# Stage preparation moved into the stages before it, and one rounding moved to ScalarE, in a six-stage transformer kernel

### Which function is being tuned?

```python
# L0_xattn: cross-attention with rotary positions (softmax(QK)V, 16 heads of 16, 375 context rows)
# L0_ffn: quantised feed-forward
def weight_quant(w):
    scale = 1.0 / jnp.clip(jnp.mean(jnp.abs(w)), 1e-05)
    return jnp.clip(jnp.round(w * scale), -1, 1) / scale
h = bit_linear(x, w1)                       # 256 -> 1024
h = depthwise_conv1d(h.transpose(0, 2, 1), conv_w, conv_b)   # 3 taps
return bit_linear(jax.nn.silu(h), w2)       # 1024 -> 256
# L1_attn: causal self-attention, 16 heads of 16
# L1_xattn: cross-attention with relative positions, 16 heads of 64
q = _heads(x @ Wq)
dist = jnp.clip(jnp.arange(TEXT)[None, :] - jnp.arange(nq)[:, None], -MAXREL, MAXREL) + MAXREL
sim = einsum('bihd,bjhd->bhij', q, k) * SCALE
sim = sim + jnp.einsum('bihd,ijd->bhij', q, rel_k[dist]) * SCALE
# L1_ffn: feed-forward with weights alpha * sign(w); x and the hidden values stay exact
```

### What was edited?

Three things are moved. (1) The weights of l0ff are prepared during the rotary cross-attention: sums of absolute values in 8 pieces on ScalarE, one matmul for the total, rounding in 24 VectorE steps of 128x512, and the 24 tap diagonals on GpSimd. (2) The first batch of l1xa is begun in the causal stage, once that stage has finished x of batch 0: the turning of x, q's projection and the relative keys run in slots 6 to 10, and the results go to memory; l1xa starts by reading q and the skewed products back. (3) In l1ff the second bfloat16 part of x is rounded by ScalarE in place of GpSimd.

```diff
@@ causal_attention, tensor @@
+            def next_turn_x():
+                pe.wait_ge(norm.x_ready, 1)
+                out = begin(("next x",))
+                for c in range(EC):
+                    last = nc.tensor.transpose(out[:, c * S:(c + 1) * S], x[:, 0, c * P:(c + 1) * P], ident[:S, :S])
+                last.then_inc(raw, 1)
+
+            def next_project_q(half):
+                wait_taken(pe, ("next x",))
+                out = begin(("next q", half))
+                for m in range(4):
+                    for c in range(EC):
+                        at = (4 * half + m) * P
+                        last = nc.tensor.matmul(out[:, m * S:(m + 1) * S], relative["w_q"][:, c, at:at + P],
+                                                next_xT[:, c, :], start=(c == 0), stop=(c == EC - 1))
+                last.then_inc(raw, 1)
+
+            def next_relative_keys(half):
+                if half == 0:
+                    pe.wait_ge(rel_k_ready, 1)
+                wait_taken(pe, ("next q", 1))
+                outs = [begin(("next rel", 2 * half + odd)) for odd in range(2)]
+                for i in range(4):
+                    for odd in range(2):
+                        rows = slice(odd * DH, odd * DH + DH)
+                        last = nc.tensor.matmul(outs[odd][:S, i * WIDE:(i + 1) * WIDE], next_q[rows, 4 * half + i, :],
+                                                rel_wide[rows, :], start=True, stop=True, tile_position=(odd * DH, 0))
+                        if i == 3:
+                            last.then_inc(raw, 1)
...
+                if n == NEXT:
+                    next_turn_x()
+                if n in (NEXT + 1, NEXT + 2):
+                    next_project_q(n - NEXT - 1)
+                if n in (NEXT + 3, NEXT + 4):
+                    next_relative_keys(n - NEXT - 3)
...
+        @block.sync
+        def _(sp):
+            wait_taken(sp, ("next q", 1))
+            sp.dma_start(store["first_q"], next_q[:]).then_inc(next_out, 16)
+            for half in range(2):
+                wait_taken(sp, ("next rel", 2 * half + 1))
+                heads = slice(half * PAIRS, half * PAIRS + PAIRS)
+                sp.dma_start(store["rel"][0][:, heads, 0:WIDE], next_rel[:, heads, :]).then_inc(next_out, 16)
+            sp.wait_ge(next_out, 16 * 3)
@@ cross_attention_rope @@
+            def sum_weights():
+                pe.wait_ge(abs_done, 2 * PIECES)
+                pe.wait_ge(ones_set, 1)
+                out = begin_misc(("sum", 0))
+                nc.tensor.matmul(out[:, 0:2 * PIECES], ones[:], abs_sum[:], start=True, stop=True).then_inc(misc_raw, 1)
...
+            def add_up(k):
+                if k == 0:
+                    act.wait_ge(weights_loaded, 16 * len(quantised_loads))
+                else:
+                    act.wait_ge(abs_done, k)
+                at = k % PIECES * PIECE
+                nc.scalar.activation(w_abs[:], raw_w[k // PIECES][:, at:at + PIECE], ACT.Abs,
+                                     accum_out=abs_sum[:, k:k + 1]).then_inc(abs_done, 1)
...
+            def scale_weights():
+                wait_misc(dve, ("sum", 0))
+                nc.vector.tensor_reduce(sum_abs[:], ps_m[:, 0:2 * PIECES].rearrange("p (i k) -> p i k", i=2), AX_X,
+                                        ALU.add).then_inc(misc_dve, 1)
+                wait_misc_taken(dve, ("sum", 0))
+                nc.vector.tensor_scalar(quantised["mean_abs"][:], sum_abs[:], 1.0 / (E * HID), 1e-5, ALU.mult,
+                                        ALU.max).then_inc(scale_chain, 1)
+                dve.wait_ge(scale_chain, 1)
+                nc.vector.reciprocal(w_scale[:], quantised["mean_abs"][:]).then_inc(scale_chain, 1)
+
+            def round_piece(k, step):
+                i, at = k // PIECES, k % PIECES * PIECE
+                piece = raw_w[i][:, at:at + PIECE]
+                if step == 0:
+                    dve.wait_ge(scale_chain, 2)
+                    nc.vector.tensor_scalar(piece, piece, w_scale[:, i:i + 1], ROUND, ALU.mult, ALU.add).then_inc(
+                        round_chain, 1)
+                elif step == 1:
+                    dve.wait_ge(round_chain, 3 * k + 1)
+                    nc.vector.tensor_scalar(piece, piece, ROUND, 1.0, ALU.subtract, ALU.min).then_inc(round_chain, 1)
+                else:
+                    dve.wait_ge(round_chain, 3 * k + 2)
+                    nc.vector.tensor_scalar(whole_w[i][:, at:at + PIECE], piece, -1.0, None, ALU.max).then_inc(
+                        round_chain, 1)
+
...
+                if i < 3 and n > SUM_AT and rounded < 6 * PIECES:
+                    round_piece(rounded // 3, rounded % 3)
+                    rounded += 1
...
+            def make_diagonals(m):
+                if m == 0:
+                    pool.wait_ge(weights_loaded, 16 * len(quantised_loads))
+                for k in range(3):
+                    nc.gpsimd.tensor_scalar(quantised["tap_diag"][:, m, k, :], ident[:], quantised["taps"][:, m, k:k + 1],
+                                            None, ALU.mult)
@@ ffn_quantised, scalar @@
-            for i in range(2):
-
-                wait(act, abs_done, i)
-                nc.scalar.activation(w_abs[:], raw[i][:], ACT.Abs, accum_out=abs_sum[:, i:i + 1]).then_inc(abs_done, 1)
-            for m in range(FC):
-                for k in range(3):
-                    last = nc.scalar.activation(tap_diag[:, m, k, :], ident[:], ACT.Identity, scale=taps[:, m, k:k + 1])
-            last.then_inc(tap_diag_ready, 1)
@@ ffn_quantised, vector @@
-            dve.wait_ge(w_sum_done, 1)
             dve.wait_ge(zeroed, 4)
-            nc.vector.tensor_scalar(mean_abs[:], ps_row[:, 0:2], 1.0 / (E * HID), 1e-5, ALU.mult, ALU.max).then_inc(
-                prep_chain, 1)
-            dve.wait_ge(prep_chain, 1)
-            nc.vector.reciprocal(w_scale[:], mean_abs[:]).then_inc(prep_chain, 1)
-            dve.wait_ge(prep_chain, 2)
-            for i, w in enumerate((w1, w2)):
-                nc.vector.tensor_scalar(raw[i][:], raw[i][:], w_scale[:, i:i + 1], ROUND, ALU.mult, ALU.add).then_inc(
-                    prep_chain, 1)
-                dve.wait_ge(prep_chain, 3 + 2 * i)
-                nc.vector.tensor_scalar(raw[i][:], raw[i][:], ROUND, 1.0, ALU.subtract, ALU.min).then_inc(prep_chain, 1)
-                dve.wait_ge(prep_chain, 4 + 2 * i)
-                nc.vector.tensor_scalar(w[:].rearrange("p c n -> p (c n)"), raw[i][:], -1.0, None, ALU.max).then_inc(
-                    w_prep, 1)
             quantise_x(0)
@@ cross_attention_relative @@
-                sp.wait_ge(rel_out[half], 16 * (b + 1))
+                wait(sp, rel_out[half], 16 * b)
...
+            fetch_rel(0, 0)
+            sp.dma_start(q[:, 0], store["first_q"]).then_inc(q_loaded, 16)
+            fetch_rel(0, 1)
             sp.wait_ge(rel_v_ready, 1)
             for i in range(2):
                 sp.dma_start(v[BAND_AT:IMG_AT, i, 0, :].rearrange("p (h n) -> p h n", h=H),
                              low_part[0:REL, 0, 0:DH].rearrange("p (a n) -> p a n", a=1).broadcast_to([REL, H, DH])).then_inc(
                     rel_v_placed, 16)
-            send_rel(0, 0)
-            send_rel(0, 1)
-            fetch_rel(0, 0)
-            fetch_rel(0, 1)
             for n in range(QUADS + 1):
                 b, quad = n // NQ, n % NQ
...
-            project_x(0)
-            project_q(0, 0)
-            project_q(0, 1)
             pe.wait_ge(rel_k_ready, 1)
-            for half in range(2):
-                relative_keys(0, half)
+            pe.wait_ge(q_loaded, 16)
             for n in range(QUADS + AV_LAG):
...
-            take_x(0)
-            take_q(0, 0)
-            take_q(0, 1)
-            for i in range(4):
-                take_rel(0, i)
@@ ffn_binary, scalar @@
+            def second_of_x(b):
+                act.wait_ge(x_less, b + 1)
+                nc.scalar.copy(x_parts[:, b % X_KEEP, 1], x_rest[:, b % 2]).then_inc(x_second, 1)
...
             take_x(1)
+            second_of_x(0)
+            second_of_x(1)
             gelu(0, 0)
...
                 if is_batch(b + 2):
                     gelu(b + 2, 0)
                     gelu(b + 2, 1)
+                if is_batch(b + 4):
+                    second_of_x(b + 4)
@@ ffn_binary, gpsimd @@
-            def second_of_x(b):
-                pool.wait_ge(x_less, b + 1)
-                if b >= X_KEEP:
-                    pool.wait_ge(h_raw, 2 * (b - X_KEEP + 1))
-                nc.gpsimd.tensor_copy(x_parts[:, b % X_KEEP, 1], x_rest[:, b % 2]).then_inc(x_second, 1)
```

More of the change, by code:

```diff
@@ L176, in causal_attention_weights, with causal_attention @@
     return w, loads
-def causal_attention(nc, shared, name, weights):
+def causal_attention(nc, shared, name, weights, relative, store):
     NQ, STRIP, STRIPS = 4, 32, 4
@@ L201, in causal_attention @@
         oT = buf.sb("oT", [P, EC, S])
+        NEXT = 6
+        REL, PAIRS = 2 * MAXREL, H // 2
```

(86 more changed lines are left out.)

28 lines of the change are left out of this document (15 added, 13 removed).

### Where does the old version spend its time?

The page is one execution under the profiler, slowest core; times in us unless marked ns, Lnnn a source line. Parts: engine busy times, 40 slices in busy tenths (PEclk is TensorE's granted clock), DMA queues, the critical chain, the costliest instruction groups (busy, mean ns, idle before and its releaser), DMA issues. The chain is left out here.

```text
span 1857.5 us, 49645 instructions
## 1 busy us (share of the span) xinstructions
PE 1664.9 (90%) x16932; PEld 1251.6 (67%) x16932; DVE 1368.5 (74%) x4960; ACT 1018.3 (55%) x3387; POOL 804.7 (43%) x1409
## 2 busy tenths in 40 slices
PE   6999999999869999985999799759999999999796
PEld 5666666666536666654998677537777777777696
DVE  5799999999445565554888677447787777778798
ACT  3566666666414444435333455457667776677374
POOL 2344434444321111111111455347777777767376
PEclk9999999999989999997999899879999999999899
DMA  9532434323334332210200000166767677765100
GB/s 278 190 106 89 155 104 135 106 95 129 121 87 117 90 80 70 68 29 22 22 2 1 1 2 2 40 142 161 179 164 182 166 185 185 182 177 149 36 20 23
DMA packets 215935, 190.25 MB, mean 102 GB/s; under 512 B 148500, under 2 KB 190308, under 8 KB 215684
## 3 DMA queue, kind: packets, MB, share of 16 engines
q1 hardware_dynamic: 192964, 136.08, 26.9%
q10 hardware_dynamic: 22720, 51.00, 9.4%
HBM read 94.42 MB, written 76.28 MB: 92 GB/s over the span
## 5 line engine op out<-in xcount | busy, mean ns | idle before, releaser
L2549 POOL TENSOR_SCALAR l1xa_probs<-l1xa_probs,l1xa_inverse,l1xa_gain 112x282 f32<-112x282 f32 (+2 forms) x768 | 349.0, 472 | 163.5 <-DVE l1xa_inverse L2446 163.2
L1601 DVE TENSOR_REDUCE l0xa_less_old<-l0xa_ps_r 112x2 f32<-112x750 f32 x128 | 114.3, 936 | 115.2 <-PE l0xa_ps_r L1418 115.2
L2373 ACT ACTIVATE l1xa_probs<-l1xa_ps_s,l1xa_neg_max 112x282 f32<-112x282 f32 (+1 forms) x512 | 191.9, 386 | 0.0
L1141 POOL TENSOR_TENSOR l0sa_probs<-l0sa_kept,l0sa_exps 128x448 f32<-128x448 f32 x64 | 65.1, 1017 | 261.1 <-issue 189.1
L1085 DVE MATCH_REPLACE8 l0sa_left<-l0sa_top,l0sa_left 128x112 f32<-128x112 f32 x672 | 166.9, 258 | 0.7 <-issue 0.5
L2373 ACT ACTIVATE l1xa_probs<-l1xa_text,l1xa_neg_max 112x77 f32<-112x77 f32 x256 | 93.4, 365 | 122.9 <-DVE l1xa_neg_max L2438 122.9
L2453 DVE COPY l1xa_probsT<-l1xa_ps_r 128x448 f32<-128x448 f32 x256 | 143.6, 617 | 17.2 <-PE l1xa_ps_r L2258 14.8
L2258 PE MATMUL l1xa_ps_r<-all_ident,l1xa_probs 112*96 112x112 f32 (+2 forms) x1024 | 134.9, 277 | 17.3 <-DVE l1xa_probsT L2453 8.3
L895 PE MATMUL l0sa_ps_r<-l0sa_audio,ctxp_w_k_audio 128*128 128x282 f32 x512 | 137.5, 408 | 3.8 <-ACT l0sa_values L1037 3.7
L1083 DVE MAX8 l0sa_top<-l0sa_left 128x8 f32<-128x112 f32 x672 | 136.2, 261 | 0.4
L903 PE MATMUL l0sa_ps_r<-ctxp_w_v_audio,l0sa_audio 128*126 128x512 f32 (+1 forms) x288 | 135.7, 599 | 0.4
(11 more groups left out here) (279 smaller groups left out, 3990.4 us busy)
## 6 DMA issues: line engine op xcount, KB each, us to landing
scratch_k<-l0sa_keys SPq DMA_DIRECT2D x32, 750.0 KB, 4.2
l1xa_kT<-scratch_k ACTq DMA_DIRECT2D x64, 375.0 KB, 4.8
scratch_v_audio<-l0sa_values SPq DMA_DIRECT2D x32, 504.0 KB
scratch_rel<-l1xa_rel SPq DMA_DIRECT2D x32, 444.5 KB, 6.1
l1xa_v<-scratch_v_audio ACTq DMA_DIRECT2D x32, 384.0 KB
l1xa_skew<-scratch_rel SPq DMA_DIRECT2D x32, 269.5 KB, 3.6
scratch_spread<-l1xa_probs SPq DMA_DIRECT2D x64, 134.8 KB, 5.8
l0xa_context<-in_ctxT SPq DMA_DIRECT2D x16, 375.0 KB, 3.8
```

The source lines that it names most:

```text
L1601: nc.vector.tensor_reduce(less_old[:, b % 2, first:first + NQ + 1:NQ], banks(("query", n, half))[:S, :, 0:CTX], AX_X, ALU.max, negate=True ...
L2373: last = nc.scalar.activation(probs[:, n % PROBS, h, to:end], sources[j], ACT.Exp, bias=neg_max[:, n % 2, j, h:h + 1], accum_out=total[:, ...
L2549: last = nc.gpsimd.tensor_scalar(at, at, inverse[:, n % 2, j, h:h + 1], gain[:, j:j + 1], ALU.mult, ALU.mult)
```

### How fast was the old version?

| | before |
|---|---|
| median of 3 runs | 1865.39 us |
| profiled execution | 1859.32 us, span 1857.5 us |
| TensorE busy | 1664.9 us (90%) |
| VectorE busy | 1368.5 us (74%) |
| ScalarE busy | 1018.3 us (55%) |
| GpSimd busy | 804.7 us (43%) |
| first 48 convolution products of l0ff, and the next 48 | 6.59 us and 5.51 us |
| last write of x before the l0ff barrier, before the l1xa barrier | at 855.57 us, at 1194.93 us |

### Faster or slower?

The edit saved 1.3% of the run time.

The changed kernel took 1840.63 us (median of 4 runs, 1837.2 to 1844.35), against 1866.34 us for the kernel before in the same comparison: a ratio of 0.9865, 95% interval 0.984 to 0.989, so 25.7 us less. The profiled execution has a span of 1836.4 us against 1857.5, 21.1 us less.

A forecast was written before the change was run, and what follows sets the result against it. Where the change acts, chains bound the kernel, not an engine. Terms -12.1 - 1 - 16 + 6 + 2 - 1, about -22 us, took 1865.4 to 1843.5 us; 8 times in 10 between 1836 and 1854.

The forecast's parts named there:

- The start of the quantised feed-forward, forecast 12.1 us: l0ff after its barrier: with weights ready, VectorE starts on x about 0.5 us after ScalarE does now, saving 12.1 us.
- The further 1 us counted for the first convolution products: l0ff: shorter TensorE idle time spares part of the 1.1 us by which the first 48 products are slower; 1 us.
- The start of the relative cross-attention, forecast 16 us: l1xa: skewed read issued right after the barrier, about 1196.2, lands near 1206, so VectorE's first addition gains 16 us.
- The feared collision with the loads of keys and values: l1xa start: skewed read queued against 3 MB of loads lands only at 1218, gain of 4; part of the slower case.
- The causal stage pays 6 us: Causal stage: TensorE, busy 55.0 of 60 us, takes the added products nearly in full; costs 6 us.
- The rotary cross-attention pays 2 us, since the pieces fall into idle time: l0xa: VectorE busy 69.7 and ScalarE 52.1 of 120 us, so the moved pieces mostly fall into idle time; costs 2 us.
- 1 us at most, VectorE's own work does not change: l1ff: VectorE busy 66.5 of 70 us, its work unchanged; less work on GpSimd gives it 1 us at most.

### Why was the prediction right, and where it was off?

The main cause of the outcome is that the two chains behind barriers are gone. All engines meet at a barrier before each stage, and what stood first in the two stages had to be done alone: the weights of the quantised feed-forward held VectorE off x for 12.1 us, and the first batch of the relative cross-attention (project q, write, read back with a skew) held its first addition for 17.5 us. Against these 29.6 us stand what the stages that took over the work pay, 6.4 us in the rotary cross-attention and 5.1 us in the causal stage, and a third gain, 4.6 us in the binary feed-forward, where GpSimd has one cast per batch less. Each was tried alone. With only the weights moved the kernel took 1855.1 us against 1863.5, with only the first batch moved 1850.0, with only x's second part rounded by ScalarE 1859.0; the ratios of the three parts alone (0.9958, 0.993, 0.997) multiply to 0.9859, and the whole change measured 0.9865 (0.984 to 0.989). So within what the runs tell apart the parts add up. Forecast were 1843.5 us, measured 1840.6.

- **The start of the quantised feed-forward, forecast 12.1 us:** measured 12.1 us from the last exponential of the stage before it (23.4 to 11.3 us), of which 11.8 us lie behind the last write of x (13.95 to 2.2 us). The further 1 us counted for the first convolution products, after a shorter idle time of TensorE, is not shown: the first 48 took 6.17 us against 6.59, but 6.13 to 7.64 us in the four traces with the weights moved and 6.23 to 6.59 in the three without, and the stage behind its start is as long as before (157.7 and 158.1 us, 157.7 to 159.2 over the seven traces).
- **The start of the relative cross-attention, forecast 16 us:** measured 17.5 us. The step was that the skewed read could be issued after the barrier and would land 9.6 us later. The size was near, the reason given for it was not: the skewed read was no longer last, and the forecast had no term for the read of q that stands beside it. The scores waited for q, issued at 1197.94 and used at 1204.44, 6.5 us, and the addition at 1206.07 waited for the scores. The feared collision with the loads of keys and values did not set the start: the first half of the skewed read landed after 4.9 us. The second half took 16.9 us to land, where it took 5.6 before, but the stage behind its start was no longer for it (517.8 us, 518.4 before).
- **The causal stage pays 6 us:** measured 5.1 us, and 5.7 with the first batch moved alone (158.0 to 158.4 us in the three traces without the added products, 162.7 to 165.2 in the four with them). TensorE was 92% busy there (55.0 of 60 us), and the added products are 3.9 us of projection and 2.2 of relative keys: such a stage pays nearly the whole of its added work.
- **The rotary cross-attention pays 2 us, since the pieces fall into idle time:** this term was too small; the stage grew by 6.4 us. The 24 rounding steps did fall into idle time (153.6 us over their quads, 153.9 before), and the eight sums of absolute values cost 1.6 us. What was missed is a single small product. The sum of the absolute values went into the bank of PSUM that all small products of the stage share, directly ahead of the product that turns the attention's output back; TensorE stood 1.93 us until VectorE had worked through two score blocks and taken the sum. Then the clock fell for part of 5 us, and the key projection took 4.06 us for 2.69. Together 4.0 us: from the first exponential of quad 25 (a quad is four heads of one batch) to that of quad 26 passed 9.73 us for 5.77. The stall is in all three traces with the sum at that place, the lower clock in one: in the two others the same stretch lost 2.3 us (8.05 for 5.77). The rest of the 6.4, 1.1 us, is a wait for small copies that varies as much without the moved weights. With the sum placed about 5 us earlier (3.3 us ahead of the first exponential of quad 25 instead of 1.7 us behind it), where VectorE has no score block to read first, that stretch was back to 5.77 us.
- **The binary feed-forward, "1 us at most, VectorE's own work does not change":** wrong in size; it was 4.6 us, and 5.3 with that rounding moved alone. The step that failed is "VectorE's own work does not change": the number of VectorE's instructions did not change, but their length did. Its residual addition took 1.15 us per batch in the steady part and now takes 0.83, each of its two third parts of the hidden values 0.69 us on average and now 0.62; together 0.32 + 2 x 0.075, or 0.47 us, for each of about ten batches, and one batch took 5.92 us and now takes 5.44. More of GpSimd's casts used to run beneath them. When GpSimd was given an equally large cast that nothing reads, the stage went back to 112.9 us and the addition to 1.15 us.

The last point agrees with the Trainium skill, page "SBUF — State Buffer", section "Who interferes with whom": a VectorE instruction with two inputs in on-chip memory contends with a GpSimd instruction that reads there, and one with a single such input, outside the fast two-port modes, does not. The trace agrees on both: the addition of two such tiles took 0.42 us with no cast beneath it, 0.83 with one cast of the hidden values and 1.15 with two, and the scaling that reads PSUM and one such tile took 0.41 us before, after, and with the cast that nothing reads, each time with a GpSimd cast beneath it in the steady part. The same page of the Trainium skill calls it an exclusive lock on a shared pair of ports; no run here shows the ports. That one waits for the other to end does show: 51 times in the seven traces an addition and such a cast started within 4 ns of each other, and 46 times the addition took 0.83 us and the cast 0.56, 5 times the addition 0.43 and the cast 0.85.

The missed terms had opposite signs (4.4 us too little loss in the rotary stage, 3.6 us too little gain in the binary feed-forward), and so nearly cancelled. That the total came within 3 us of the forecast is in part luck.

In the profiled executions 2.4 us of difference lie ahead of anything that was changed (548.7 against 551.1 us to the first exponential of the rotary cross-attention; 548.7 to 553.4 over the seven traces). The relative cross-attention behind its first addition, where all seven do the same work, took 514.3 to 519.8 us over the seven. That is spread between executions, and a reason why a single trace shows 21.1 us and the medians 25.7. It is not explained further.

### What carries over to other kernels?

Look at what each engine does alone right behind a barrier: weights that are already loaded, or a first item whose input has long been ready, can be prepared in the stage before, and the price is mostly what that stage's busiest engine has to add (5.1 us here for 6.1 us of products). When work is slipped into an engine's idle time, check less its length than the tile it takes its turn in: a 0.4 us product in a shared, ordered bank cost 2.3 us because its reader came to it late, and 4.0 us in the trace where the clock fell behind the gap; the same product about 5 us earlier cost nothing that the trace shows at that step. And an engine that is not on the critical path can still lengthen the instructions of one that is: compare mean durations of the same group in both traces, not only waits.

### What did the runs show of the hardware?

- A 1.9 us gap of TensorE was followed by a mean granted clock of 0.66 over the next 5 us in one kernel, and by 1.00 in two others with the same gap and the same instructions around it (the weights moved alone, and the whole change with a cast that nothing reads). The same stall cost 4.0 us in the first and 2.3 us in the others.
- The same 128x224 cast to bfloat16 takes 0.37 us on GpSimd at its shortest and 1.50 us in the steady part of the binary feed-forward, where VectorE is 95% busy; on ScalarE it takes 0.38 us there. That the longer time is waiting, and not work, is inferred from the shortest one.
- A 448 KB read of q, issued right behind a barrier between the two halves of a skewed read of 269.5 KB each and beside four reads of keys of 375 KB, could be used 6.5 us after its issue. The half issued ahead of it landed in 4.9 us, the half issued behind it in 16.9 us.
- A VectorE addition of two 112x256 tiles in on-chip memory and a GpSimd cast of 128x448 that overlap do not share the time: one waits. Started within 4 ns of each other they took 0.83 and 0.56 us, or 0.43 and 0.85.
